# Column logits of layer 1 by DMA through a line of SBUF and DRAM instead of transpositions, bias rows by DMA, in a four-layer graph kernel

## What was changed

- `f_logits1` on TensorE stays for pairs 1 to 3 (`LOCAL = 3`). For pairs 4 to 8 the column logits travel by DMA: two transfers put the 128 logits of each graph, 4 bytes from each partition, into one partition's `line`; a third writes the 256 numbers to a line of DRAM; a fourth reads that line back into all 128 partitions (`columns`). ScalarE's leaky ReLU and VectorE's mask then work on `columns` in SBUF instead of on a PSUM bank.
- The rows `b3` and `b_out` go into all partitions by two broadcasting DMAs. Before, two matmuls against a line of ones spread them, and VectorE copied them out of PSUM; one such matmul, for the sum of `bk`, stays.
- Of the 16 matmuls on zeros (`keep_clock`), 14 stay: 13 at the start, one in the middle.
- The table of PSUM banks and the lists of all engines are in another order, the DMA queue's too: the first transposed adjacency comes ahead of `g1` and `wout`. `warm` and the bias rows have other places in SBUF.

```diff
+    LOCAL = 3
-        warm = sb("warm", [P, 512], bf16)
+        line = sb("line", [1, G * N])
+        columns = sb("columns", [P, G * N])
+        line_dram = nc.dram_tensor("line_dram", [1, G * N], fp32).ap()
-        bk_rows, b3_row, bout_row = sb("bk_rows", [KHOPS, D]), b_rows[0:1, 0, :], b_rows[0:1, 1, :]
+        bk_rows, warm = x4[0:KHOPS, 0, :], x4[:, 1, :].bitcast(bf16)
...
+        def scores1(n):
+            return bank("COL_LOGITS1", n)[:, 0:G * N] if n <= LOCAL else columns[:, :]
+
+        def columns_in(n):
+            return upto("COL_LOGITS1", n) if n <= LOCAL else upto("columns", n - LOCAL)
...
             def load_bias_rows():
                 sp.dma_start(bk_rows[:, :], l0_bk).then_inc(sem["b_in"], 16)
-                sp.dma_start(b3_row, l2_b3.rearrange("(a n) -> a n", a=1)).then_inc(sem["b_in"], 16)
-                sp.dma_start(bout_row, l3_bout.rearrange("(a n) -> a n", a=1)).then_inc(sem["b_in"], 16)
+
+            def load_row_biases():
+                sp.dma_start(b3_bc, l2_b3.rearrange("(a n) -> a n", a=1).broadcast_to([P, D])).then_inc(sem["row_biases"], 16)
+                sp.dma_start(bout_bc, l3_bout.rearrange("(a n) -> a n", a=1).broadcast_to([P, D])).then_inc(sem["row_biases"], 16)
...
+            def logits_out(n):
+                sp.wait_ge(*upto("wh_logits", n))
+                again(sp, "columns", n - LOCAL, 1)
+                for g in range(G):
+                    sp.dma_start(line[0:1, g * N:(g + 1) * N], wh_logits[:, g, 1:2], allow_slow_non_contiguous=True).then_inc(sem["line"], 16)
+
+            def columns_all(n):
+                sp.wait_ge(sem["line"], 48 * (n - LOCAL) - 16)
+                sp.dma_start(line_dram, line[0:1, :]).then_inc(sem["line"], 16)
+                sp.wait_ge(*upto("line", n - LOCAL))
+                again(sp, "masked1", n, 1)
+                sp.dma_start(columns[:, :], line_dram.broadcast_to([P, G * N])).then_inc(sem["columns"], 16)
...
             load_weight("wq")
-            load_weight("w1")
             load_weight("wv")
             load_adj(2)
+            load_weight("w1")
+            load_adj(3)
+            load_adj_t(1)
+            load_adj_t(2)
             load_weight("g1")
             load_weight("wout")
-            load_adj_t(1)
...
+            load_adj(8)
+            logits_out(4)
+            columns_all(4)
+            load_x(8)
+            logits_out(5)
+            columns_all(5)
             load_adj_t(5)
-            load_adj(7)
-            load_x(8)
-            load_adj(8)
+            load_adj_t(6)
+            logits_out(6)
             store(1)
-            load_adj_t(6)
+            columns_all(6)
+            load_adj_t(7)
+            logits_out(7)
             store(2)
-            load_adj_t(7)
+            columns_all(7)
             load_adj_t(8)
+            logits_out(8)
+            columns_all(8)
             store(3)
...
             def f_logits1(n):
-                act.wait_ge(*upto("COL_LOGITS1", n))
+                act.wait_ge(*columns_in(n))
                 for g in range(G):
-                    scores = bank("COL_LOGITS1", n)[:, g * N:(g + 1) * N]
+                    scores = scores1(n)[:, g * N:(g + 1) * N]
                     last = act.activation(scores, scores, ACT.Prelu, bias=wh_logits[:, g, 0:1], alpha=SLOPE)
...
             def biases():
                 dve.wait_ge(sem["bias_rows"], 1)
-                dve.tensor_copy(bias_rows[:, 0:2, :], bank_of("bias", 1, 0)).then_inc(sem["bias_rows"], 1)
-                dve.tensor_copy(bias_rows[:, 2, :], bank_of("bias", 1, 1)[:, 0:D]).then_inc(sem["bias_rows"], 1)
+                dve.tensor_copy(bsum, bank("bias", 1)[:, 0:D]).then_inc(sem["bias_rows"], 1)
...
             def f_wh_logits(n):
-                again(dve, "COL_LOGITS1", n, 1)
+                again(dve, "COL_LOGITS1", min(n, LOCAL + 1), 1)
+                again(dve, "line", n - LOCAL, 1)
...
             def biases(**after):
...
-                pe.wait_ge(sem["b_in"], 48)
-                mm(bank_of("bias", 1, 0)[:, 0:D], ones[:, :], bk_rows[:, :])
-                mm(bank_of("bias", 1, 0)[:, D:2 * D], ones[0:1, :], b3_row)
-                mm(bank_of("bias", 1, 1)[:, 0:D], ones[0:1, :], bout_row).then_inc(sem["bias_rows"], 1)
+                pe.wait_ge(sem["b_in"], 16)
+                mm(bank("bias", 1)[:, 0:D], ones[:, :], bk_rows[:, :]).then_inc(sem["bias_rows"], 1)
...
             keep_clock(1, WARM_UP)
+            f_transpose0(1)
             keep_clock(2, 1)
-            attention_constant()
-            keep_clock(3, 1)
-            keep_clock(4, 1)
-            keep_clock(5, 1)
-            f_transpose0(1)
             attention0()
             attention1()
             biases(h0_lo=1)
+            attention_constant(att0=1)
```

More of the change, by code:

```diff
@@ L146, in build @@
         wv_t, w1_t = x3, x3_biased
-        b_rows = x4[0:KHOPS, :, :]
-        bk_rows, b3_row, bout_row = sb("bk_rows", [KHOPS, D]), b_rows[0:1, 0, :], b_rows[0:1, 1, :]
+        bk_rows, warm = x4[0:KHOPS, 0, :], x4[:, 1, :].bitcast(bf16)
         ps = ctx.enter_context(nc.psum_tensor("ps", [P, 8, 512], fp32))
         BANK = {
[L153 to L161, removed]
[3 rows of a table removed]
[L165 to L171, removed]
[16 rows of a table removed]
-            "warm": (0, 0, 1, 1, 1),
+            "attc": (1,),
+            "att0": (1,),
+            "T_h0": (0, 5, 1, 3, 0, 2, 0, 3),
+            "SUP2": ((3, 4), (3, 6), (1, 4), (2, 6), (6, 7), (7, 5), (5, 3), (4, 1)),
+            "bias": (0,),
+            "COL_LOGITS0": (3, 3, 1, 2, 4, 1, 4, 1),
+            "AGG1": (4, 6, 0, 4, 3, 3, 0, 2),
+            "att1": (2,),
+            "TRANS_T": (3, 3, 1, 2, 4, 5, 2, 4),
+            "AGG0": (0, 2, 5, 1, 0, 6, 4, 3),
+            "Z1": (4, 6, 2, 1, 1, 0, 6, 4),
+            "COL_LOGITS1": (3, 3, 5),
+            "H_PRIME": (3, 2, 6, 5, 0, 6, 5, 4),
+            "ZT": (5, 3, 1, 5, 4, 6, 2, 1),
+            "Y1": (2, 5, 4, 5, 3, 2, 7, 5),
+            "SUP_A": (7, 6, 5, 6, 4, 2, 5, 7),
+            "Y2": (6, 6, 1, 6, 4, 7, 2, 1),
+            "SUP_B": (7, 5, 0, 1, 1, 2, 3, 3),
+            "OUT": (3, 1, 4, 3, 5, 6, 3, 3),
[16 rows of a table added]
+            "warm": (0, 1, 7),
         }
@@ L206, in build @@
             wh_logits COL_LOGITS1 logits1 masked1 neg_max1 exp1 att1 Z1 z1_hi z1_lo H_PRIME cap neg
-            parts exp_neg x2 x2_biased shift1 shift2 exp_adj bias_sum mask_col both_in penalty bias_T ZT zt_hi zt_lo Y1
+            parts exp_neg x2 x2_biased shift1 shift2 exp_adj bias_sum line columns both_in penalty bias_T ZT zt_hi zt_lo Y1
             y1_hi y1 y1_lo SUP_A sup_a Y2 y2_hi y2 y2_lo SUP_B sup_b sup_b_lo adj_hi adj_lo OUT x3 x3_biased T_h3 h3_hi h3_lo
@@ L214, in build @@
         sem = {n: ctx.enter_context(nc.semaphore(f"s_{n}")) for n in names}
-        STEPS = {"att0": 3, "c0": 3, "bias_rows": 3, "trans": 4, "att1": 2, "norm0": 3, "norm1": 3, "norm2": 3, "norm3": 3,
+        STEPS = {"att0": 3, "c0": 3, "bias_rows": 2, "line": 16 * G + 16, "columns": 16, "trans": 4, "att1": 2, "norm0": 3, "norm1": 3, "norm2": 3, "norm3": 3,
                   "x3": G, "hn0": G, "hn1": G, "hn2": G, "hn3": G, "h3_hi": C, "y1_hi": C, "y1": C, "y1_lo": C,
@@ L431, in _ @@
             power(0, 3)
+            distance(1)
             power(1, 1)
             power(0, 4)
-            distance(1)
             power(1, 2)
             power(0, 5)
+            x2_bias(1)
             power(2, 1)
             power(1, 3)
-            x2_bias(1)
             power(0, 6)
+            x2_bias(2)
+            masks(1)
             power(2, 2)
@@ L443, in _ @@
             power(1, 4)
-            x2_bias(2)
             power(2, 3)
-            masks(1)
+            power(0, 7)
+            masks(2)
+            x2_bias(3)
             bias(1)
@@ L449, in _ @@
             distance(2)
-            x2_bias(3)
-            masks(2)
-            power(0, 7)
+            power(1, 5)
+            bias(2)
+            power(3, 2)
+            distance(3)
             masks(3)
-            power(3, 2)
-            power(1, 5)
+            power(0, 8)
+            x2_bias(4)
             power(2, 4)
-            bias(2)
-            x2_bias(4)
+            bias(3)
+            masks(4)
             power(1, 6)
@@ L461, in _ @@
             power(3, 3)
+            distance(4)
             power(2, 5)
-            distance(3)
+            bias(4)
+            power(1, 7)
+            x3_bias(3)
             x2_bias(5)
[L465 to L468, removed]
             power(3, 4)
-            distance(4)
-            power(1, 7)
-            bias(4)
+            x2_bias(6)
+            power(2, 6)
             masks(5)
-            distance(5)
-            power(2, 6)
             x3_bias(4)
             power(3, 5)
+            masks(6)
             power(1, 8)
-            x2_bias(6)
+            distance(5)
             power(2, 7)
-            masks(6)
             bias(5)
@@ L485, in _ @@
```

(379 more changed lines are left out.)

621 lines of the change are left out of this document (254 added, 367 removed), and 35 rows, old and new, of the table BANK.

## The program it belongs to

```python
def layer1(h, adj, W, a):                       # h: 128 x 256 per graph
    Wh = einsum('bsi,io->bso', h, W)
    Wh1, Wh2 = Wh @ a[:256], Wh @ a[256:]
    e = leaky_relu(Wh1 + swapaxes(Wh2, 1, 2), 0.2)
    attention = softmax(where(adj > 0.5, e, -9e15), axis=1)
    return elu(einsum('bst,bto->bso', attention, Wh))

for each layer:  x = x + layer(relu(layernorm(x)), ...)
# layer 2: three graph convolutions, the last with bias b3
# layer 3: attention with 8 heads of 64, adj added to it, then @ W_out + b_out
```

## Where the time went without the edit

| | |
|---|---|
| time, median of 3 | 295.33 us (293.67 to 297.35) |
| the profiled execution's own time | 294.0 us |
| its span on the slowest core | 292.0 us (the cores 290.2 to 292.0) |
| PE busy | 285.8 us, 98% of the span, granted clock 1.000 |
| PE weight loads busy | 266.4 us, 91% |
| DVE busy | 254.2 us, 87% |
| ACT busy | 198.7 us, 68% |
| POOL busy | 74.7 us, 26% |
| chain that ended last | PE 84%, DMA 4%, SyncE's queue 4%, DVE 3%, ACT 3% |
| DMA | 11.48 MB, 14910 packets, mean 39 GB/s |

### Profiler output for the unedited kernel

The page is one execution under the profiler, slowest core; times in us unless marked ns, Lnnn a source line. Parts: engine busy times, 40 slices in busy tenths (PEclk is TensorE's granted clock), DMA queues, the critical chain, the costliest instruction groups (busy, mean ns, idle before and its releaser), DMA issues.

```text
span 292.0 us, 7307 instructions; the slowest of 8 cores (290.2 to 292.0 us)
## 1 busy us (share of the span) xinstructions
PE 285.8 (98%) x2442; PEld 266.4 (91%) x2442; DVE 254.2 (87%) x968; ACT 198.7 (68%) x638; POOL 74.7 (26%) x114
## 2 busy tenths in 40 slices
PE   8998999999999999999999999999999999999996
PEld 3787899999999999999999999999999899989895
DVE  2699999999999998989999889889989769648994
ACT  1388774879689757965686778676874895228571
POOL 2000112303339030207213410224123223160001
PEclk9999999999999999999999999999999999999999
DMA  6992462002003000100010000100010001010002
GB/s 132 271 299 58 128 90 53 4 0 56 0 4 70 22 1 3 37 2 18 3 38 19 2 1 2 54 2 2 2 36 2 1 3 36 2 36 3 2 1 72
DMA packets 14910, 11.48 MB, mean 39 GB/s; under 512 B 2965, under 2 KB 13978, under 8 KB 14874
## 3 DMA queue, kind: packets, MB, share of 16 engines
q1 hardware_dynamic: 14874, 11.03, 14.4%
HBM read 8.93 MB, written 2.10 MB: 38 GB/s over the span
## 4 chain that ended last, share of the span: by engine, by line
PE 84%; DMA 4%; SPq 4%; DVE 3%; ACT 3%; issue 1%; ACTq 0%
PE ps L1609 76%; PE ps L1922 5%; DMA adj_ji<-adj_t 4%; PE ps L1623 2%; ACT area_a L681 2%; SPq L268 2%; PE ps L1751 1%; SPq L290 1%; SPq L286 1%; PE ps L1770 1%; DVE stats L968 0%; DVE product L1082 0%; PE ps L1729 0%; DVE wout_lo L1015 0%; DVE ps L1176 0%
## 5 line engine op out<-in xcount | busy, mean ns | idle before, releaser
L372 POOL TENSOR_TENSOR rstd<-veps,expo 128x2 f32<-128x2 f32 x32 | 23.2, 725 | 123.8 <-DVE veps L976 123.7
L681 ACT ACTIVATE area_a<-ps,row_max 128x128 f32<-128x128 f32 x128 | 45.3, 399 | 6.1 <-DVE row_max L1176 6.0
L1176 DVE CUSTOM_DVE_ANT_0 ps<-penalty,ps 128x128 f32<-128x128 f32 x128 | 32.8, 321 | 2.0 <-PE ps L1609 1.9
L681 ACT ACTIVATION_READ_ACCUMULATOR area_a<-ps,row_max 128x1 f32 x128 | 30.7, 240 | 0.0
L414 POOL TENSOR_TENSOR x_biased<-x,bias_rows 128x256 f32<-128x256 f32 x16 | 11.8, 756 | 66.9 <-DVE x L1207 62.4
L968 DVE BATCH_NORM_STATS2 stats<-x 128x6 f32<-128x256 f32 x64 | 23.8, 413 | 5.4 <-DMA x<-x 5.4
L1609 PE MATMUL ps<-k_lo,h_hi 128*128 128x256 f32 (+1 forms) x96 | 26.3, 286 | 0.1
L1609 PE MATMUL ps<-k_hi,h_hi 128*128 128x256 f32 (+1 forms) x96 | 25.7, 280 | 0.0
L1609 PE MATMUL ps<-k_hi,h_lo 128*128 128x256 f32 (+1 forms) x96 | 24.6, 296 | 0.0
L1186 DVE TENSOR_TENSOR area_a<-area_a,inv_exps 128x512 f32<-128x512 f32 x32 | 22.3, 711 | 0.2
L1193 DVE TENSOR_TENSOR area_b<-ps,bias_T 128x512 f32<-128x512 f32 x32 | 21.2, 683 | 1.0 <-PE ps L1922 1.0
(11 more groups left out here) (175 smaller groups left out, 963.4 us busy)
## 6 DMA issues: line engine op xcount, KB each, us to landing
x<-x SPq DMA_DIRECT2D x8, 256.0 KB, 3.5
out_x<-x SPq DMA_DIRECT2D x7, 256.0 KB, 2.1
area_a<-l_wqkv SPq DMA_DIRECT2D x3, 512.0 KB, 8.0
adj_ij<-adj SPq DMA_DIRECT2D x8, 128.0 KB, 4.0
adj_ji<-adj_t SPq DMA_DIRECT2D x8, 128.0 KB, 3.6
area_b<-l_wk SPq DMA_DIRECT2D x3, 256.0 KB, 7.3
area_c<-l_w SPq DMA_DIRECT2D x2, 256.0 KB, 9.0
area_c<-l_wout SPq DMA_DIRECT2D x1, 512.0 KB, 12.7
```

The lines of the kernel that those rows point to most:

```text
L372: gp.tensor_tensor(rstd[k][n % 2][:, :], veps[k][n % 2][:, :], expo[:, :], ALU.pow).then_inc(sem[f"rstd{k}"], 1)
L681: e = act.activation(half(exps, q)[:, i, :], bank(f"dots{q}", n)[:, i * N:(i + 1) * N], ACT.Exp, bias=half(row_max, q)[:, i:i + 1], scale= ...
L1176: last = dve.tensor_tensor_reduce(out=scores, in0=penalty[n % 2][:, q // 2, :], in1=scores, scale=1.0, scalar=CAP, op0=ALU.add, op1=ALU.mi ...
```

## Expected

TensorE was taken as the bound, busy all 40.00 us from 80 to 120 us. Transpositions 1.9 us plus 0.6 us from the start-up, no wait for the detour, gave about 2.5 us off 295.33: 292.8 us, range 289.5 to 297.5.

## On the chip

New time over old: 1.0089, so slower.

| | before | after |
|---|---|---|
| time, median | 294.3 us | 297.06 us |
| ratio to before, 95% interval | | 1.0089 (1.0074 to 1.0104) |
| span of the slowest core in the profile | 292.0 us | 295.4 us |
| PE busy | 285.8 us | 286.4 us |
| DVE busy | 254.2 us | 252.9 us |

What follows compares the result with a forecast made beforehand.

Steps and rivals of the forecast that it cites:

- the price of the bias part: Start-up on TensorE: two bias matmuls leave, 1.0 us; with warm-up 1.7 us, a third counted, 0.6; replacing loads unpriced.
- The transpositions: Middle of the kernel on TensorE: ten of sixteen column transpositions leave, 1.9 of 3.1 us, all counted as gain.
- The detour: Column logits via line, DRAM and broadcast, five pairs: 7 to 9 us each, mostly covered by VectorE steps, no wait counted.
- The way to the other side: In-order DMA queue delivers columns late or holds back adjacencies: two more us per pair, 303 us; slower by over 2%: 0.08.

## Review

### Why the prediction was wrong

The forecast was 292.8 us, a gain of 2.5 us, and the kernel took 297.06 us against 294.3 us before, a ratio of 1.0089 (1.0074 to 1.0104).

**The main cause.** The change loads the two bias rows as broadcasts into all 128 partitions, 128 KB each instead of 1 KB, and puts them into the one DMA queue ahead of the load of pair 5's x (the input of the fifth of the eight pairs of graphs). On the slowest core that x then took 7.45 us to land instead of 2.5 to 3.1; VectorE stood still 3.8 us for it and TensorE 3.2 us, and behind that wait TensorE's granted clock was 0.85, 0.50 and 0.80 in three stretches of 2 us. Three measurements show it. With the two loads moved behind that x and nothing else changed, the new kernel took 293.64 us, a ratio to before of 0.9984 (0.9966 to 1.0003), 3.1 us less. The bias part alone in the old kernel, ahead of the x, gave 297.48 us, a ratio of 1.0106 (1.0062 to 1.0150); in it the four cores on which the x landed late, in 5.3 to 6.9 us, have spans of 292.4 to 296.2 us, and the four on which it landed in 2.6 to 3.5 us have 290.2 to 290.7 us. The same part behind the x gave 292.56 us, a ratio of 0.9946 (0.9928 to 0.9964).

**The step that failed: the price of the bias part.** The prediction counted two matmuls that leave (1.0 us, a third of it on the path), and gave the loads that replace them no price at all. It estimated the transfers of the column logits, and passed over these two, which move 256 KB while weights are still arriving. Moving them from ahead of the x to behind it was worth 3.1 us in the new kernel (ratio 1.0089 against 0.9984) and 4.7 us in the old one with the bias part alone (1.0106 against 0.9946). What the two matmuls and their copies give back was too small in the sum as well: the bias part behind the x gained 1.6 us, where 0.3 us had been counted, a third of 1.0. A matmul that becomes a transfer is not removed. It moves to another queue, and there it has neighbours. The place, directly ahead of a load of x, stands in the new list of the DMA queue, in a part that the diff above leaves out.

**The transpositions: mis-sized.** The sum took 3.1 us for sixteen transpositions as 1.9 us for ten, since TensorE was busy 40.00 us of 40 in the middle. With the ten left out of the old kernel, and nothing in their place, the time fell by 0.56 us (ratio 0.9981, 0.9965 to 0.9997, so 0.1 to 1.0 us). From 80 to 120 us the weight loads fell by 0.66 us on the slowest core while VectorE stayed at 38.6 us of 40. So a busy share of 100% on TensorE was no proof that its removed busy time shortens the run; VectorE, at 38.5 us of the 40, was nearly as full. That the two engines hold each other back there is what these rows suggest; it was not tested by making VectorE faster.

**The detour: right in the trace of the change.** The column logits of pairs 4 to 8 now go to all partitions by four transfers for each pair. The estimate was 7 to 9 us from logits to columns, and enough VectorE steps in between to cover it. For pair 4 the logits were ready at 81.5 us, and the last transfer was issued at 85.36 us; with its median of 4.3 us that is 89.7 us, 8.2 us in all. The masked logits came 10.5 to 18.4 us after the logits in the five pairs, against 2.9 to 5.7 us in the old order. With the transfers left out of the new kernel the ratio was 1.0074 (1.0051 to 1.0096), which the interval with them overlaps. The new order of the lists is what makes room: with the detour put alone into the old order the kernel took 323.83 and 328.27 us in two executions, a ratio of 1.1081, and ScalarE waited 29.9 us for the columns. That holds for the one place in the queue that was tried.

**The way to the other side: the right queue, the wrong transfer.** The prediction named the in-order DMA queue as the strongest way to a slower kernel, through late columns or adjacencies, at 303 us. The queue it was, through a load of x that stood behind the new broadcasts. The Trainium skill, "DMA: Bandwidth & Descriptors", section "Queues, rings and completion order", says that on each DMA engine "descriptors are consumed in ring order", so a load issued from the same queue should stand behind earlier ones on every engine that they share. The moved step agrees with it: pair 5's x landed in 4.8 to 7.4 us, depending on the core, behind the broadcasts, and in 2.6 to 3.0 us ahead of them.

**Where the rest of the gain went.** The bias part at its better place is worth 1.6 us, and the whole change with the same correction only 0.5 us. So the detour with its removed transpositions, the warm-up and the new order of the lists together cost about 1.1 us net in place of gaining the 1.9 us that the transpositions were counted for; the two intervals, 0.9928 to 0.9964 and 0.9966 to 1.0003, do not overlap, though they come from different comparisons with the kernel before. Which of the three costs it was not separated: leaving out the transfers alone brought the new kernel 0.4 us by the ratios, 1.0074 against 1.0089, and the intervals overlap.

### What to carry to other kernels

When work moves from an engine to a DMA, price the transfer at its new place: how many bytes it is as written (a broadcast writes all partitions), what is in flight, and which load behind it an engine is about to need. A load that nothing needs yet belongs behind the one that is needed at once. Here GpSimd first read the bias rows at 46.1 us, while VectorE stood waiting for the x from 37.3 us on; the order of the two alone was worth 1.6% in the old kernel and 1.05% in the new one. And before counting removed TensorE work as time, look at how full the next engine is in the stretch: with VectorE at 38.5 us of 40, about 30% of the removed busy time was gained, between 5% and 53% by the interval.

### What the runs showed of the hardware

The DMA engines were occupied while little moved. Stretches of the kernel after, core 5, with the DMA share and GB/s as the last two columns:

```profile
28.00:30.00 2.00, 2.00 (x16) 1.59 (x15) 1.92 (x11) 1.24 (x4) 0.17 (x1) 1.00 1.05 335
...
32.00:34.00 2.00, 1.47 (x13) 1.23 (x12) 1.97 (x6) 1.81 (x7) 0.00 (x0) 1.00 1.22 60
34.00:36.00 2.00, 2.00 (x18) 1.91 (x17) 1.90 (x10) 0.90 (x2) 0.00 (x0) 1.00 0.61 17
36.00:38.00 2.00, 2.00 (x17) 1.92 (x16) 1.17 (x7) 1.25 (x3) 0.67 (x1) 1.00 0.94 35
```

While the weights arrive the engines are full at 335 GB/s; with the broadcasts in flight they are at 0.61 to 1.22 with 17 to 60 GB/s. With the broadcasts behind the x, the stretch from 34 to 36 us of core 3 had a share of 0.32 at 98 GB/s, and the same broadcasts landed in 4.4 and 5.3 us. So what they cost differed between the two places. Whether it is the one source row that all partitions read, the other cores doing the same at the same time, or the backlog of weights, was not separated.

A single wait of TensorE of 3.2 us was followed by a granted clock that fell from 1.00 to 0.50 in the stretch from 45 to 47 us, and one of 2.6 us on core 7 was followed by 0.57 from 44 to 48 us. The cores that waited 1.0 to 2.2 us at this place kept a mean clock of 0.999 to 1.000, and so did one that waited 2.5 us in the old kernel with the bias part alone.
